# A retention block's group norm: the head mean inside the turning matmul, squares on ScalarE, and operands left in PSUM

## The chip, the cores and the metric

The kernel runs on all eight cores of one Trainium2 chip. Each batch row is given to two cores, which share no work: both compute the row's attention and FFN, and each finishes one half of the tokens. The metric is the device time of the slowest core, in microseconds (us). The engines are called TensorE (PE in the rows; PEld its weight loads), VectorE (DVE), ScalarE (ACT), GpSimd (POOL) and SyncE (SP).

## What is computed

The whole is a decoder layer: two retention layers with an FFN each, then a quantized mixing product and a gated MLP. The change is in the retention part alone. Of the reference it is this, per layer `i`:

```python
def group_norm(y, g, b):                       # over each head's 64 values
    yh = y.reshape(b_, s, HEADS, HEAD)
    yh = (yh - mean(yh)) * rsqrt(var(yh) + EPS)
    return yh.reshape(y.shape) * g + b
xn = layer_norm(x)
q, k, v = xn @ Wq, xn @ Wk, xn @ Wv            # 8 heads of 64
scores = einsum('bnhd,bmhd->bhnm', q, k) * D   # D: causal, decaying
y = group_norm(einsum('bhnm,bmhd->bnhd', scores, v))
ret = (silu(xn @ Wg) * y) @ Wo + x
```

512 tokens, 512 features, 8 heads, 2048 hidden features in the FFN; the values are fp32, and each product is made of high and low parts.

## The kernel before

**Tiling.** A layer's attention is cut in 8 items: a chunk of two heads (128 features) and a half of the tokens (256), in the order of `ITEMS`: (0,0), (1,0), (0,1), (1,1), (2,0), (3,0), (2,1), (3,1) as (chunk, half). The 8 FFN items of the layer follow, with chunks of 512 hidden features. An item is numbered `n` over both layers and `i` within its layer. Every product is three matmuls (high by high, high by low, low by high), `split_product` at lines 189 to 194, so most matmuls stand at L192 to L194.

**Order.** Each engine has its own program, written by hand: `attn_item` and `ffn_item` stand once for each engine, and semaphores connect them. An engine works strictly in the order written. Around one item it goes like this.

- TensorE: `kv_rows` (keys and values as rows into bank 0), the q role, `values(n - 1)` (scores by values of the item before, in items 1 to 6), `key_turn`, `attn_out(n - 2)` in two parts, `sum_turn(n - 1)` between them (it turns y back to rows and adds its high and low halves, by a product with `ident_stacked`, L425), `scores(n)` (L382), `key_state` where the half is 0, the gate role, `turn_back(n - 1)` (L432). In the last item `attn_out` comes right behind `kv_rows`, and `sum_turn`, `ln_turn` and `values(n)` come behind the scores. In the first FFN item `attn_out`, `sum_turn` and `turn_back` of the last attention items stand between the four `ffn_head` products.
- ScalarE: it copies keys and values out of bank 0 (L820), makes the high parts (`q_hi`, `v_hi`, `kr_hi`, `k_hi`, `diag_hi`), copies y (`y_copy`, L815), applies silu to the gate, the affine part of the group norm (`y_affine`, L800) and the gate's high part (`gated_hi`, L807).
- VectorE: `v_decayed` (L1137), the low parts of q and k, the group norm's statistics (`y_stats` at L1077 to L1084: four `bn_stats`, four `bn_aggr`, one addition), `y_centre` (L1090), the two maskings (`mask_scores`, L1116), `y_scale` (L1096), the low part of the scores, weight splits, the `gate` (L1100) and `gated_low` (L1104). Low parts are all made by `low` at L992, so they are told apart by their tiles.
- GpSimd: the low parts of v, of the keys as rows and of the second masked scores (`diag_low`, L1515), the powers of the norms (L1490, L1495), and in items 0, 3, 4 and 7 half of a weight chunk's split (`split_in`, L1486 and L1509).

The operands of `v_decayed`, `y_scale`, `gate` and `gated_low` all lie in SBUF. The scores of a half against itself are two blocks of 128 keys by 256 queries; of the second block the first 128 queries lie before the keys, and the mask sets them to zero.

Of the kernel before, what the change touches and what calls it, by code (L numbers as in the profile page):

```python
# [41 lines left out]
MASKS = 5  # L42
# [16 lines left out]
kv_copied q_hi q_low k_hi k_low kr_hi kr_low v_decayed v_hi v_low st_sum st_hi st_low masked diag_hi diag_low diag_low_pool g_silu  # L59
y_copied y_stats y_aggr y_eps y_pow y_centred y_normed y_affine y_gated gated_hi gated_low a_added  # L60
# [13 lines left out]
def decoder_kernel(nc, x, wa_attn, wb_attn, wa_ffn, wb_ffn, params, b2, consts, decay,  # L74
# [6 lines left out]
    with ExitStack() as ctx:  # L81
# [23 lines left out]
        kv = sb("kv_rows", [P, 2, HT, 2, P], f32)  # L105
# [5 lines left out]
        gt = sb("y_gate", [P, HALF], f32)  # L111
# [6 lines left out]
        mask = sb("causal", [P, HT * HALF], f32)  # L118
# [14 lines left out]
        ystats = sb("y_stats", [P, 4, 6], f32)  # L133
        ymv = sb("y_mean_var", [P, 4, 2], f32)
# [12 lines left out]
        S_diag = attn_area[:, 3072:5120].rearrange("p (r s n) -> p r s n", r=2, s=2)  # L147
# [3 lines left out]
        masked = nc.alloc_sbuf_tensor_at("masked_scores", [P, 2, 2 * HALF], f32, offset=attn_at + 4 * 6144)  # L151
# [99 lines left out]
        def _(sp):  # L251
# [23 lines left out]
            for dst, src in ((dec[:, :, :, :, :].rearrange("p a b c d -> p (a b c d)"), decay),  # L275
                             (ident2[:, :], consts[:, P:P + HEAD]), (mask[:, :], consts[:, P + HEAD:]),
# [24 lines left out]
        def _(pe):  # L301
# [47 lines left out]
            def key_turn(n):  # L349

                pe.wait_ge(s["kv_copied"], n + 1)
                for t in range(HT):
                    mm = pe.transpose(bank[0][:, t * P:(t + 1) * P], kv[:, n % 2, t, 0, :], ident[:, :])
                mm.then_inc(s["a_kturned"], 1)
# [17 lines left out]
            def scores(n):  # L372
# [14 lines left out]
            def values(n):  # L387
# [11 lines left out]
                for r in range(2):  # L399
# [5 lines left out]
                    for t in range(HT):  # L405
                        cols = slice(t * HALF, (t + 1) * HALF)
                        if t:
                            pe.matmul(o[0:HEAD, :], vH[:, n % 2, t, r, 0, :], S_diag[:, r, 1, cols], start=False, stop=False)
                        mm = pe.matmul(o, vH[:, n % 2, t, r, :, :].rearrange("p s n -> p (s n)"), S_diag[:, r, 0, cols],
# [41 lines left out]
            def attn_item(l, i):  # L451
# [34 lines left out]
                if n:  # L486
                    pe.wait_ge(s["masked"], 2 * n)
# [1179 lines left out]
```

## Time and profile before

| | before |
|---|---|
| median of 3 runs (lowest to highest) | 582.23 us (580.76 to 582.4) |
| span of the profiled execution, slowest core | 582.6 us |
| spans of its eight cores | 575.0 to 582.6 us |
| TensorE busy | 504.8 us (87%) |
| its weight loads | 454.8 us (78%) |
| VectorE busy | 437.1 us (75%) |
| GpSimd busy | 249.0 us (43%) |
| ScalarE busy | 208.1 us (36%) |
| DMA, mean rate | 81 GB/s |
| chain of work that ended last | TensorE 49%, VectorE 24%, issue 13%, GpSimd 6%, ScalarE 5% |

A row of the timeline gives the start and the length in us, the engine, the line, the operation, what it writes and reads, how many such instructions are merged, and in brackets how long the engine stood idle before it and what ended that. A row of the windows gives, for a stretch of the span, the busy time and the number of instructions of each engine, and the granted clock of TensorE as a share of 2.4 GHz.

### The profile page before, as it was taken

What the parts mean: (1) busy time and instruction counts of PE and PEld (TensorE: products, weight loads), DVE (VectorE), ACT (ScalarE), POOL (GpSimd) and SP (SyncE); (2) the same over time, 40 slices, a digit from 0 to 9 for tenths busy, and PEclk for the clock granted to TensorE, in tenths of its full rate; (3) what the DMA queues carried; (4) which work ended last, traced back from release to release, by engine and by line L of the source; (5) the groups of instructions that cost most, each with busy time, mean ns of one, the idle gap of its engine ahead of it and who ended that gap; (6) DMA issues with size and microseconds to landing.
All of it is one profiled execution on the core that took longest, in us unless ns stands there. A gap on an engine that the chain in (4) does not pass through costs nothing.

```text
span 582.6 us, 8705 instructions; the slowest of 8 cores (575.0 to 582.6 us)
## 1 busy us (share of the span) xinstructions
PE 504.8 (87%) x3400; PEld 454.8 (78%) x3400; DVE 437.1 (75%) x725; ACT 208.1 (36%) x375; POOL 249.0 (43%) x181
## 2 busy tenths in 40 slices
PE   1699889859999999998898869999995664999997
PEld 0688789758898997987897768999984533999995
DVE  6688797997847456798778978669567877388883
ACT  2345235326332223543344353343222522142320
POOL 4434552562256154225624632454333601337551
PEclk9999789988999999998899889999997776799999
DMA  8403201410342010022005073212121020037630
GB/s 240 150 2 109 74 1 34 184 74 0 145 145 91 19 70 5 1 91 91 1 2 217 1 254 145 72 73 109 37 73 38 0 72 1 1 108 210 171 91 37
DMA packets 10201, 47.14 MB, mean 81 GB/s; under 512 B 1712, under 2 KB 1840, under 8 KB 5808
## 3 DMA queue, kind: packets, MB, share of 16 engines
q1 hardware_dynamic: 9872, 46.49, 24.3%
q8 instruction: 27, 0.44, 0.3%
q10 hardware_dynamic: 288, 0.09, 0.1%
q14 instruction: 14, 0.11, 0.1%
HBM read 46.05 MB, written 0.52 MB: 80 GB/s over the span
## 4 chain that ended last, share of the span: by engine, by line
PE 49%; DVE 24%; issue 13%; POOL 6%; ACT 5%; DMA 1%; SPq 0%; POOLq 0%; DVEq 0%; ACTq 0%
PE bank L192 14%; PE bank L193 14%; PE bank L194 14%; DVE v_decayed_rows L1137 3%; POOL w_in L1509 2%; DVE masked_scores L1116 2%; DVE resid L1110 2%; DVE x_rows L1031 2%; DVE y_gate L1100 2%; POOL ffn_hidden L1486 2%; DMA raw_in<-wa_attn_dram 1%; PE bank L425 1%; POOL w_in L1486 1%; PE bank L382 1%; DVE stats L1018 1%
## 5 line engine op out<-in xcount | busy, mean ns | idle before, releaser
L192 PE MATMUL bank<-x_turned,w_in 128*128 128x256 f32 x528 | 156.4, 296 | 1.0 <-ACT x_turned L967 1.0
L193 PE MATMUL bank<-x_turned,w_in 128*128 128x256 f32 x528 | 154.2, 292 | 0.0
L194 PE MATMUL bank<-x_turned,w_in 128*128 128x256 f32 x528 | 153.6, 291 | 0.0
L192 PEld LDWEIGHTS bank<-x_turned,w_in 128*128 128x128 f32 x528 | 106.2, 201 | 3.1 <-ACT x_turned L967 1.4
L193 PEld LDWEIGHTS bank<-x_turned,w_in 128*128 128x128 f32 x528 | 106.4, 202 | 0.8
L194 PEld LDWEIGHTS bank<-x_turned,w_in 128*128 128x128 f32 x528 | 106.1, 201 | 0.0
L1486 POOL TENSOR_TENSOR ffn_hidden<-hidden,one 128x512 fp32r<-128x512 f32 x41 | 50.0, 1224 | 111.8 <-ACT hidden L888 71.8
L992 DVE TENSOR_TENSOR ffn_hidden<-hidden,ffn_hidden 128x512 fp32r<-128x512 f32 x41 | 56.2, 1382 | 41.7 <-POOL ffn_hidden L1486 41.7
L1509 POOL TENSOR_TENSOR w_in<-raw_in,w_in 128x1024 fp32r<-128x1024 f32 x25 | 65.5, 2618 | 2.0
L192 PE MATMUL bank<-w_out,ffn_hidden 128*128 128x512 f32 x164 | 64.7, 394 | 0.0
L193 PE MATMUL bank<-w_out,ffn_hidden 128*128 128x512 f32 x164 | 64.1, 391 | 0.0
L194 PE MATMUL bank<-w_out,ffn_hidden 128*128 128x512 f32 x164 | 63.9, 390 | 0.0
L1110 DVE TENSOR_TENSOR resid<-resid,bank 128x512 f32<-128x512 f32 x64 | 42.9, 680 | 23.2 <-PE bank L194 23.2
L888 ACT ACTIVATE hidden<-bank,params 128x256 f32<-128x256 f32 x64 | 30.2, 474 | 72.6 <-PE bank L194 72.5
L1486 POOL TENSOR_TENSOR w_in<-raw_in,one 128x1024 fp32r<-128x1024 f32 x25 | 48.7, 1949 | 0.0
L992 DVE TENSOR_TENSOR w_in<-raw_in,w_in 128x1024 fp32r<-128x1024 f32 x23 | 41.2, 1790 | 1.8 <-ACT w_in L777 1.7
L1515 POOL TENSOR_TENSOR attn_work<-masked_scores,attn_work 128x512 fp32r<-128x512 f32 x16 | 21.9, 1367 | 48.2 <-ACT attn_work L850 48.2
L192 PE MATMUL bank<-w_in,x_turned 128*128 128x256 f32 x128 | 38.5, 301 | 4.3 <-DVE x_turned L992 4.1
L850 ACT ACTIVATE attn_work<-masked_scores 128x512 fp32r<-128x512 f32 x32 | 20.1, 630 | 58.0 <-DVE masked_scores L1116 57.9
L783 ACT ACTIVATE w_out<-raw_out 128x1024 fp32r<-128x1024 f32 (+2 forms) x25 | 29.9, 1197 | 26.1 <-PE bank L194 26.1
L1495 POOL TENSOR_TENSOR rstd<-var_eps,minus_half 128x2 f32<-128x2 f32 (+1 forms) x17 | 11.6, 685 | 59.6 <-DVE var_eps L1026 59.6
L193 PE MATMUL bank<-w_in,x_turned 128*128 128x256 f32 x128 | 37.1, 290 | 0.0
(198 smaller groups left out, 1039.1 us busy)
## 6 DMA issues: line engine op xcount, KB each, us to landing
raw_in<-wa_mlp_dram SPq DMA_DIRECT2D x9, 1024.0 KB, 7.4
raw_in<-wa_attn_dram SPq DMA_DIRECT2D x8, 1024.0 KB, 5.2
raw_in<-wa_ffn_dram SPq DMA_DIRECT2D x8, 1024.0 KB, 7.1
raw_out<-wb_ffn_dram SPq DMA_DIRECT2D x8, 1024.0 KB, 4.9
raw_out<-wb_mlp_dram SPq DMA_DIRECT2D x9, 512.0 KB, 3.9
raw_out<-wb_attn_dram SPq DMA_DIRECT2D x8, 256.0 KB, 2.7
quant_area_attn<-quant_w_dram SPq DMA_DIRECT2D x1, 1024.0 KB, 4.8
quant_area_attn<-x_rows_dram SPq DMA_DIRECT2D x1, 1024.0 KB, 8.9
```

The costliest lines, as they stand in the source:

```text
L192: pe.matmul(out_, wh, vh, start=start, stop=False)
L193: pe.matmul(out_, wh, vl, start=False, stop=False)
L194: return pe.matmul(out_, wl, vh, start=False, stop=stop)
L783: act.activation(WB[:, g % 2, 0, 0:n], rawB[:, g % 2, 0:n], ACT.Copy).then_inc(s["wb_hi"], 1)
L850: act.activation(S_diag[:, r, 0, :], masked[:, r, :], ACT.Copy).then_inc(s["diag_hi"], 1)
L888: act.activation(hid[:, ft, :], bank[ft][:, 0:HALF], ACT.Gelu_apprx_tanh, bias=b1[:, l * CHUNKS + c, ft:ft + 1]).then_inc(s["f_gelu"], 1)
L992: return dve.tensor_tensor(dst, full, f(hi), ALU.subtract)
L1110: dve.tensor_tensor(resid(h)[:, t, :], resid(h)[:, t, :], bank[6 + t][:, :], ALU.add).then_inc(s[added], 1)
L1137: dve.tensor_tensor(vdec[:, :, :, :], kv[:, n % 2, :, 1, :].rearrange("p t (r n) -> p t r n", r=2), dec[:, c, 0, HT * h:HT * (h + 1), :].u ...
L1486: return pool.tensor_tensor(hi, full, one[:, 0:1].to_broadcast([P, n]), ALU.mult)
L1509: pool.tensor_tensor(WA[:, g % 2, 1, 0:WSPLIT], rawA[:, g % 2, 0:WSPLIT], f(WA[:, g % 2, 0, 0:WSPLIT]), ALU.subtract).then_inc(s["wa_lo_po ...
L1515: pool.tensor_tensor(S_diag[:, 1, 1, :], masked[:, 1, :], f(S_diag[:, 1, 0, :]), ALU.subtract).then_inc(s["diag_low_pool"], 1)
```

## The change

- `sum_turn` multiplies with `centre`, which is `ident_stacked` less 1/64 everywhere, so that its result has the head's mean taken out. `centre` is made once, by one VectorE instruction in the first item. `y_centre` and the `bn_stats` and `bn_aggr` go.
- ScalarE squares that result (`y_square`) into `y_squares`; VectorE sums the squares (`y_sum`) and scales and adds the epsilon in one small instruction. `y_scale` reads the product's result from PSUM.
- The affine part is written to the free half of bank 5 (`gated_f`), the gate multiplies it there, and both parts of the gated values are read from there. `sum_turn` therefore waits for `gated_low` of the item before, where it waited for `y_affine`.
- ScalarE copies only the keys out of bank 0. `v_decayed` reads the values from the bank, and `key_turn`, which writes the bank, waits for it.
- Of the second score block only the 128 queries that are not masked out are computed: scores, mask, high and low parts and the product with the values work on 384 columns instead of 512. The first of the two maskings is done in place in PSUM; the next scores and the third `ffn_head` wait for the low part that reads it (`diag_low`).

```diff
                 for j in range(HT):
-                    keys = slice(j * P, (j + 1) * P)
+                    keys, rest = slice(j * P, (j + 1) * P), slice(j * P, HALF)
                     ...
-                            mm = pe.matmul(bank[2 + r][:, j * HALF:(j + 1) * HALF], kT[rows, n % 2, kp, keys], qT[rows, n % 2, qp, :],
+                            mm = pe.matmul(bank[2 + r][:, j * HALF:HALF + j * P], kT[rows, n % 2, kp, keys], qT[rows, n % 2, qp, rest],
...
-                        mm = pe.matmul(o, vH[:, n % 2, t, r, :, :].rearrange("p s n -> p (s n)"), S_diag[:, r, 0, cols],
+                        mm = pe.matmul(o[:, rest], vH[:, n % 2, t, r, :, :].rearrange("p s n -> p (s n)"), S_diag[:, r, 0, cols],
...
             def key_turn(n):
-                pe.wait_ge(s["kv_copied"], n + 1)
+                pe.wait_ge(s["v_decayed"], n + 1)
...
             def sum_turn(n):
                 pe.wait_ge(s["y_copied"], n + 1)
                 if n:
-                    pe.wait_ge(s["y_affine"], n)
+                    pe.wait_ge(s["gated_low"], n)
                 else:
-                    pe.wait_ge(s["masks_loaded"], 16 * MASKS)
+                    pe.wait_ge(s["centre_set"], 1)
                 ...
-                        mm = pe.matmul(bank[5][:, at_:at_ + HEAD], yT[:, r, t * P:(t + 1) * P], ident2[:, :], start=True, stop=True)
+                        mm = pe.matmul(bank[5][:, at_:at_ + HEAD], yT[:, r, t * P:(t + 1) * P], centre[:, :], start=True, stop=True)
...
                 if n:
                     pe.wait_ge(s["masked"], 2 * n)
+                    pe.wait_ge(s["diag_low"], n)
                 scores(n)
...
-                act.activation(gt[:, :], bank[5][:, 0:HALF], ACT.Identity, scale=gn[:, 0, lc:lc + 1],
+                act.activation(gated_f, bank[5][:, 0:HALF], ACT.Identity, scale=gn[:, 0, lc:lc + 1],
...
+            def y_square(n):
+                act.wait_ge(s["a_summed"], n + 1)
+                act.activation(ysq[:, :, :].rearrange("p j n -> p (j n)"), bank[5][:, 0:HALF], ACT.Square).then_inc(s["y_squared"], 1)
...
             def attn_item(l, i):                                  # ScalarE
-                act.activation(kv[:, n % 2, :, :, :].rearrange("p t r n -> p (t r n)"), bank[0][:, :], ACT.Copy).then_inc(s["kv_copied"], 1)
+                act.activation(krow[:, n % 2, :, :], kv_bank[:, :, 0, :], ACT.Copy).then_inc(s["k_copied"], 1)
                 ...
+                if 1 <= i < NI - 1:
+                    y_square(n - 1)
                 diag_hi(0)
                 if i == NI - 1:
                     diag_hi(1)
+                    y_square(n - 1)
                     ln_affine(2 * l + 1, 0, ATTN_LN_BANKS)
...
             def ffn_item(l, i):                                   # ScalarE, behind the second Gelu
+                    if i == 0 and ft == 1:
+                        y_square(n)
...
+            def y_sum(n):
+                dve.wait_ge(s["y_squared"], n + 1)
+                dve.tensor_reduce(yss[:, :], ysq[:, :, :], AX.X, ALU.add).then_inc(s["y_summed"], 1)
+                dve.wait_ge(s["y_summed"], n + 1)
+                dve.scalar_tensor_tensor(out=yve[:, :], in0=yss[:, :], scalar=1.0 / HEAD, ...)
...
             def y_scale(n):
                 dve.wait_ge(s["y_pow"], n + 1)
-                dve.wait_ge(s["y_centred"], n + 1)
-                dve.tensor_tensor(yrows, yrows, yrs[:, :].unsqueeze(2).to_broadcast([P, 4, HEAD]), ALU.mult).then_inc(s["y_normed"], 1)
+                dve.tensor_tensor(yn[:, :, :].rearrange("p t (r n) -> p (t r) n", r=2),
+                                  bank[5][:, 0:HALF].rearrange("p (j n) -> p j n", n=HEAD),
+                                  yrs[:, :].unsqueeze(2).to_broadcast([P, 4, HEAD]), ALU.mult).then_inc(s["y_normed"], 1)
...
-                dve.tensor_tensor(gt[:, :], gt[:, :], sg[:, n % 2, :], ALU.mult).then_inc(s["y_gated"], 1)
+                dve.tensor_tensor(gated_f, gated_f, sg[:, n % 2, :], ALU.mult).then_inc(s["y_gated"], 1)
...
-                dve.tensor_tensor(vdec[:, :, :, :], kv[:, n % 2, :, 1, :].rearrange("p t (r n) -> p t r n", r=2),
+                dve.tensor_tensor(vdec[:, :, :, :], kv_bank[:, :, 1, :].rearrange("p t (r n) -> p t r n", r=2),
                                   dec[:, c, 0, HT * h:HT * (h + 1), :].unsqueeze(3).to_broadcast([P, HT, 2, HEAD]),
                                   ALU.mult).then_inc(s["v_decayed"], 1)
+                if n == 0:
+                    dve.tensor_scalar(centre[:, :], ident2[:, :], -1.0 / HEAD, None, ALU.add).then_inc(s["centre_set"], 1)
```

## Rows read from the trace of the kernel before

**Rows 1.** The list of cores: span and mean granted TensorE clock of two.

```profile
core 0: 575.0 us, clock 0.943
...
core 5: 582.6 us, clock 0.935
```

**Rows 2.** TensorE's timeline on core 5, layer 0: instructions that had to wait.

```profile
26.42 0.96 PE L382 MATMUL bank<-attn_work 64*128 64x256 f32 x12 [2.48 <-DVE attn_work L992]
...
48.69 0.47 PE L192 MATMUL bank<-w_out,y_gated_parts 128*128 128x512 f32 x1 [0.81 <-issue]
...
62.38 1.66 PE L425 MATMUL bank<-ident_stacked,y_parts 128*128 128x64 f32 x8 [1.66 <-ACT y_parts L815]
...
78.25 1.10 PE L425 MATMUL bank<-ident_stacked,y_parts 128*128 128x64 f32 x8 [1.61 <-ACT y_parts L815]
...
111.71 0.47 PE L192 MATMUL bank<-w_out,y_gated_parts 128*128 128x512 f32 x1 [2.00 <-issue]
...
117.94 0.97 PE L382 MATMUL bank<-attn_work 64*128 64x256 f32 x12 [1.56 <-DVE attn_work L992]
...
121.03 1.97 PE L318 MATMUL bank<-ident,x_rows 128*128 128x128 f32 x8 [1.09 <-DVE x_rows L1031]
...
130.31 0.44 PE L432 MATMUL bank<-ident,y_rows 128*128 128x128 f32 x2 [3.68 <-DVE y_rows L1096]
```

**Rows 3.** Windows, core 5: PE, PEld, DVE, ACT, POOL busy, PEclk, DMA share, GB/s.

```profile
64.00:66.00 2.00, 2.00 (x10) 1.25 (x11) 1.86 (x11) 0.00 (x0) 0.61 (x1) 0.50 0.71 250
```

**Rows 4.** ScalarE's timeline on core 5: the copies that begin items 3 and 5.

```profile
57.18 0.58 ACT L820 ACTIVATE kv_rows<-bank 128x512 f32<-128x512 f32 x1
...
87.73 0.58 ACT L820 ACTIVATE kv_rows<-bank 128x512 f32<-128x512 f32 x1
```

**Rows 5.** The same two copies on core 0.

```profile
57.34 0.58 ACT L820 ACTIVATE kv_rows<-bank 128x512 f32<-128x512 f32 x1
...
84.22 0.58 ACT L820 ACTIVATE kv_rows<-bank 128x512 f32<-128x512 f32 x1
```

**Rows 6.** VectorE's timeline on core 5 around the start of item 3.

```profile
55.34 1.48 DVE L1100 TENSOR_TENSOR y_gate<-y_gate,gate_silu 128x256 f32<-128x256 f32 x1
...
58.78 2.61 DVE L1137 TENSOR_TENSOR v_decayed_rows<-kv_rows,decays 128x256 f32<-128x256 f32 x1
```

**Rows 7.** GpSimd's timeline on core 5 in the same stretch.

```profile
58.66 2.45 POOL L1509 TENSOR_TENSOR w_in<-raw_in,w_in 128x1024 fp32r<-128x1024 f32 x1
```

**Rows 8.** All instructions of a line: count, ns (min/median/max), first and last start, form.

```profile
L1137 DVE TENSOR_TENSOR v_decayed_rows<-kv_rows,decays x16: 407/426/2614, 23.0 to 319.7; 128x256 f32<-128x256 f32 x16
...
L1090 DVE TENSOR_TENSOR y_rows<-bank,y_mean_var x16: 409/417/418, 39.9 to 346.8; 128x256 f32<-128x256 f32 x16
...
L1116 DVE TENSOR_TENSOR masked_scores<-bank,causal x32: 673/684/692, 31.0 to 329.7; 128x512 f32<-128x512 f32 x32
```

**Rows 9.** VectorE's timeline on core 5 at the end of item 7.

```profile
127.70 2.55 DVE L1096 TENSOR_TENSOR y_rows<-y_rows,y_rstd 128x256 f32<-128x256 f32 x1
...
130.63 0.69 DVE L992 TENSOR_TENSOR x_turned<-x_affine,x_turned 128x512 fp32r<-128x512 f32 x1
```

**Rows 10.** GpSimd's timeline on core 5 at the end of item 7.

```profile
122.92 1.28 POOL L1515 TENSOR_TENSOR attn_work<-masked_scores,attn_work 128x512 fp32r<-128x512 f32 x1 [2.68 <-ACT attn_work L850]
...
127.31 2.67 POOL L1509 TENSOR_TENSOR w_in<-raw_in,w_in 128x1024 fp32r<-128x1024 f32 x1
```

**Rows 11.** ScalarE's timeline on core 5 in the first FFN item.

```profile
132.29 1.28 ACT L888 ACT_TABLE_LOAD   x1
...
136.66 1.91 ACT L783 ACTIVATE w_out<-raw_out 128x2048 fp32r<-128x2048 f32 x1 [1.17 <-PE bank L194]
```

**Rows 12.** TensorE's timeline on core 5, MLP: 256-column matmuls, then 24 of 8 columns.

```profile
500.75 0.28 PE L194 MATMUL bank<-x_turned,w_in 128*128 128x256 f32 x1
...
502.91 0.28 PE L194 MATMUL bank<-x_turned,w_in 128*128 128x256 f32 x1
...
505.52 0.25 PE L194 MATMUL bank<-router,x_turned 128*128 128x8 f32 x1
```

More of the change, by code:

```diff
@@ L41 @@
 CONSTS = 2
-MASKS = 5
+MASKS = 6
+SCORED = 384
 WSPLIT = 1024
@@ L58 @@
 a_kv a_kturned a_q a_g a_state a_diag a_values a_summed a_turned a_out
-kv_copied q_hi q_low k_hi k_low kr_hi kr_low v_decayed v_hi v_low st_sum st_hi st_low masked diag_hi diag_low diag_low_pool g_silu
-y_copied y_stats y_aggr y_eps y_pow y_centred y_normed y_affine y_gated gated_hi gated_low a_added
+k_copied q_hi q_low k_hi k_low kr_hi kr_low v_decayed v_hi v_low st_sum st_hi st_low masked diag_hi diag_low diag_low_pool g_silu centre_set
+y_copied y_squared y_summed y_eps y_pow y_normed y_affine y_gated gated_hi gated_low a_added
 f_head f_gelu f_hi f_low f_out f_added b2_added
@@ L117, in decoder_kernel @@
         ident2 = sb("ident_stacked", [P, HEAD], f32)
-        mask = sb("causal", [P, HT * HALF], f32)
+        centre = sb("centre_stacked", [P, HEAD], f32)
+        mask = sb("causal", [P, SCORED], f32)
         prm = sb("params", [P, 56], f32)
@@ L542, in ffn_item @@
                     if i == 0:
-                        pe.wait_ge(*((s["k_low"], n + 1), (s["g_silu"], n + 1), (s["masked"], 2 * n + 1), (s["masked"], 2 * n + 2))[ft])
+                        pe.wait_ge(*((s["k_low"], n + 1), (s["g_silu"], n + 1), (s["diag_low"], n + 1), (s["masked"], 2 * n + 2))[ft])
                     ffn_head(l, i, ft)
@@ L806, in gated_hi @@
                     act.wait_ge(s["a_out"], HT * (n - 1))
-                act.activation(gated[:, n % 2, 0, :], gt[:, :], ACT.Copy).then_inc(s["gated_hi"], 1)
+                act.activation(gated[:, n % 2, 0, :], gated_f, ACT.Copy).then_inc(s["gated_hi"], 1)
             def k_hi(n):
@@ L849, in diag_hi @@
                     act.wait_ge(s["masked"], 2 * n + r + 1)
-                    act.activation(S_diag[:, r, 0, :], masked[:, r, :], ACT.Copy).then_inc(s["diag_hi"], 1)
+                    act.activation(S_diag[:, r, 0, :], masked[:, :] if r else bank[2][:, 0:SCORED], ACT.Copy).then_inc(s["diag_hi"], 1)
                 def gate_silu():
@@ L1102, in gated_low @@
             def gated_low(n):
                 dve.wait_ge(s["gated_hi"], n + 1)
-                low(gated[:, n % 2, 1, :], gt[:, :], gated[:, n % 2, 0, :]).then_inc(s["gated_low"], 1)
+                low(gated[:, n % 2, 1, :], gated_f, gated[:, n % 2, 0, :]).then_inc(s["gated_low"], 1)
             def add_out(n, out_sig, added, part=range(HT)):
@@ L1115, in mask_scores @@
                     dve.wait_ge(s["diag_low_pool"], n)
-                dve.tensor_tensor(masked[:, r, :], bank[2 + r][:, :], mask[:, :], ALU.mult).then_inc(s["masked"], 1)
+                scores = bank[2 + r][:, 0:SCORED]
+                dve.tensor_tensor(masked[:, :] if r else scores, scores, mask[:, :], ALU.mult).then_inc(s["masked"], 1)
             def sum_state(n):
@@ L1183, in attn_item @@
                 dve.wait_ge(s["diag_hi"], 2 * n + 1)
-                low(S_diag[:, 0, 1, :], masked[:, 0, :], S_diag[:, 0, 0, :]).then_inc(s["diag_low"], 1)
+                low(S_diag[:, 0, 1, :], bank[2][:, 0:SCORED], S_diag[:, 0, 0, :]).then_inc(s["diag_low"], 1)
                 if i == NI - 1:
+                    y_sum(n - 1)
                     ln_split(2 * l + 1, 0, (0,))
```

58 lines of the change are left out of this document (22 added, 36 removed).

## The prediction, made before the change was run

> **What bounds the kernel now.** I read four views in this order. The list of cores says which core sets the time: core 5, 582.6 us, 7.6 us more than core 0 at a lower mean clock [rows 1]. The sum below is made on core 5's execution; the median of the runs is 582.23, so the two may be read as one (0.4 us apart), and the result is rounded to the microsecond.
>
> The page says that TensorE is busy 87% of the span and VectorE 75%, so I asked next where TensorE is *not* busy. Its timeline, with only the instructions that had to wait, gives one list per layer [rows 2]: 0.81 us in item 2, 1.66 in item 3, 1.61 in item 4, then 2.00, 1.56 and 1.09 in item 7, 3.68 at the end of item 7. That is 12.4 us; layer 1 repeats each of the seven to 0.02 us, some 208 us later. Layer 0 has 2.48 us more in item 0. Items 5 and 6 have none above 0.3: there TensorE is the bound, and VectorE's load costs nothing.
>
> The third view is the clock. After the waits of items 3 and 4 the granted clock is 0.50, the lower level (1.2 GHz), as in [rows 3]; TensorE had just stood still. Core 0 has the same two waits in layer 0 and keeps 2.4 GHz; from the start of item 3 to that of item 5 core 5 needs 87.73 - 57.18 = 30.55 us [rows 4], core 0 84.22 - 57.34 = 26.88 [rows 5]. So the lower clock costs core 5 3.7 us there, once in each layer.
>
> The fourth view, the engines' timelines, says what those waits are. In item 3 VectorE does the gate in 1.48 us and v_decayed in 2.61 [rows 6], while GpSimd splits weights (L1509, 58.66 to 61.11) [rows 7]. Undisturbed, v_decayed takes 0.426 us in the median, and 2.614 at worst [rows 8]. Each of the long ones ends just after a GpSimd instruction ends: VectorE is held for it. It happens where both inputs lie in SBUF. The same-sized y_centre, with one input in PSUM, has 409 to 418 ns over all 16, whatever GpSimd does, and the masking of 512 columns, also from PSUM, 673 to 692 [rows 8].
>
> **The change, part by part.**
>
> *Values, gate and scaling read from PSUM.* v_decayed, y_scale, gate and gated_low get one PSUM input, so by [rows 8] each takes 0.42 us. In item 3 the gate starts no earlier than 55.34 [rows 6] (it follows ScalarE's y_affine, which follows TensorE), but then runs 0.42, gated_hi 0.42, gated_low 0.42, and ends near 56.6, before the k copy of item 3 at 57.18 [rows 4]. v_decayed then ends near 58.1 instead of 61.4. Behind it on ScalarE stand v_hi and y_copy, for which the product with ident_stacked waits [rows 2]; now y_copy waits for TensorE's own values(2), and of 1.66 and 1.61 us some 0.1 each stays: **-3.1 a layer**. With these waits the fall of the clock goes: **-3.7 a layer** on core 5, nothing on core 0 in layer 0.
>
> In item 7 the projection waits 2.00 us for gated_low(5), which a held gate and a held low part delay as in item 3; both become 0.42, and TensorE comes later than that: **-2.0**. Then q_low and k_low stand behind v_decayed, two additions and the statistics. TensorE would arrive 2.0 us earlier, and v_decayed no longer costs 2.6: about 0.1 of the 1.56 is left, **-1.45**. The 1.09 before ln_turn stays (+0.1): x_rows is untouched and still waits for GpSimd.
>
> The 3.68 is y_scale: 2.55 us against GpSimd's L1509 [rows 9, 10]. It becomes 0.42, so turn_back comes early. But what is late next is the second ln_split, whose cast and subtraction are both untouched and lie against the same GpSimd weight split (2.67 us of it in [rows 10]). From ln_turn at 121.03 [rows 2] to the end of the second split at 131.32 [rows 9] are 10.3 us. After, diag_low on GpSimd is 0.3 shorter (384 of 512 columns of 1.28 us [rows 10]), the two masks 0.13 each (128 columns at the (684 - 417)/256 = 1.04 ns of [rows 8]), the hold of the first split may go by 0.2 or 0.3, and the rest of that chain is the same: **-1.0**, not -3.7.
>
> *The mean from the matmul, squares from ScalarE.* centre has the size of ident_stacked: no cost. Four bn_stats, four bn_aggr and y_centre leave VectorE, a reduction of 256 columns and a small instruction come. VectorE gets lighter where it is not the bound, so I count nothing. What it can cost is a queue: y_square stands on ScalarE behind k_hi, and in item 1 behind ln_affine and a split_out too. There the sums come later than bn_stats did, and what the shorter masks give is lost again: the 0.81 of item 2 stays and gets, as an estimate, **+0.2**. In the first FFN item it stands behind the 1.91 us split_out and a Gelu [rows 11]: VectorE's weight split and y_scale come after it, and turn_back comes, as an estimate, **+0.2** later. In the other items nothing long stands there.
>
> *The k copy.* ScalarE copies 256 columns instead of 512. key_turn now waits for v_decayed; in items 1 to 6 the values of the item before lie between, in 0 and 7 a whole role product (twelve matmuls of 0.12 [rows 12], 1.4 us), against 0.8 for copy and v_decayed. In item 0 of layer 0 v_decayed escapes the hold, but the new centre instruction, both sides in SBUF, may take it over; of the 2.48 I take 0.6, and 0.6 more for the shorter masks (0.26) and diag_low (0.3) behind it: **-1.2 once**.
>
> *The masked-out block.* Ten matmuls an item shrink from 256 to 128 columns. No row has that form. Bounds: eighteen matmuls of 256 columns take 2.16 us from start to start, 0.12 each, and the 24 of 8 columns behind them 2.61, still 0.11 each [rows 12], so with a fresh weight load width gives nearly nothing, 0.01 each; in proportion to the columns it would be 0.06 each, 0.6 an item. From the other side: nothing excludes that narrow fp32r matmuls run at a lower rate; a dearer one is a rival below. I take 0.08 an item, the 8-column row being the nearest in kind, in six items: **-0.5 a layer**.
>
> *Waits added.* The product with centre waits for gated_low of the item before, which attn_out ahead of it already waits for; scores wait for diag_low, which values ahead of them wait for. Free.
>
> *Writes to PSUM by VectorE and ScalarE* (mask, gate, y_affine) have no row. Half their time again, 0.2 us on three instructions, would be covered by the slack of items 2 to 6; up to 1 us a layer in item 7. I take nothing and keep 2 us for the range.
>
> Here a rule speaks against the change. Reads from PSUM cost the 417 ns of y_centre, and reads from SBUF the 426 of v_decayed [rows 8]. The Trainium skill ("VectorE: DVE Perf Modes", the section on the trn2 errata) gives a PSUM source 120 fixed cycles and an SBUF source 58, 65 ns more an instruction. By that rule five instructions in 16 items would take 5 us more on VectorE, and the sum would be 564 if all lay on the path; the trace does not agree.
>
> **The sum.** Per layer -3.1 -3.7 -2.0 -1.45 +0.1 -1.0 +0.2 +0.2 -0.5 = -11.2; two layers -22.5, and -1.2 once: 582.6 - 23.7 = **559 us**. Core 0, without the clock term in layer 0 and with a third of it in layer 1, comes from 575.0 to about 558, so no core is left behind.
>
> **The rivals.** (a) *Narrow matmuls are dear.* If 128 columns take as long as 512 would in proportion (twice the 0.12 of 256, 0.24), the four of values cost 0.12 more each and the three pairs of scores about as much: 0.8 an item in 14 items without other slack, some 11 us: 570. No row speaks for it, none of that width against. (b) *The other side: Square needs a table of its own.* Copy and Identity run under Silu's and Gelu's table without a load in this trace, Square has no row. A load takes 1.28 us [rows 11]; two for each of 16 squares are 41 us on ScalarE. If all lay on the path: 600, slower than before; it decides from 24 of the 41 on. The Trainium skill ("ScalarE: Activation LUTs", section on table sets) says that cheap functions such as copy and identity are in every set, and asks to batch by set; no run here shows it for Square. (c) *One SBUF input is still held*, so that the change frees nothing: the masks, the lighter item 0 and half of item 7 leave 3 us, 580. [rows 8] speak against it: 16 and 32 instructions without one long. (d) *The Squares' queue costs more*: 3 us a layer, 565. (e) *Item 7 opens up*: if the second split wins its place ahead of GpSimd, 3 us a layer and the columns' proportion, 549.
>
> **How the numbers follow.** 559: 0.66; (a) 0.10; (b) 0.04; (c) 0.04; (d) 0.09; (e) 0.07. The range, 550 to 570, takes in (a) and (d) and most of (e), and the 2 us of the PSUM writes. A measurement here can tell 0.3%, 1.7 us. Slower needs (b) or a wait that I don't see: 0.06; the same, 0.02; faster 0.92.
>
> **What would show it.** In the profile after: v_decayed, gate, gated_low and y_scale without one over 0.5 us; no wait over 0.3 in items 3 and 4, the clock 1.00 there on all cores, cores within 4 us of each other; the projection of item 7 without a wait; in its place a wait of the first FFN product for x_turned; the 0.81 of item 2 still there. A table load ahead of Square, or scores spaced wider than before, would prove me wrong.

## The result, and the profile after

The changed kernel takes **559.23 us** in the median (555.18 to 560.77) against 582.32 beside it: a ratio of 0.959 with an interval of 0.956 to 0.963. The forecast was 559. That agreement is better than the steps behind it: two groups of terms missed by several us each, in opposite directions, so that the closeness is luck. Executions in which a die ran at a lower granted clock and took longer stand in no median here.

The profiled execution has a span of 557.8 us on its slowest core, and the cores differ by 7.6 us, as they did before. Two lines of its list of cores (span, mean granted clock):

```profile
core 4: 550.2 us, clock 0.947
...
core 6: 557.8 us, clock 0.945
```

First what the change was to do. The view of all instructions of a line answers to [rows 8] (count, ns min/median/max, first and last start, form; core 6):

```profile
L1142 DVE TENSOR_TENSOR v_decayed_rows<-bank,decays x16: 408/424/427, 23.0 to 296.2; 128x256 f32<-128x256 f32 x16
L1104 DVE TENSOR_TENSOR bank<-bank,gate_silu x16: 419/420/433, 46.5 to 327.0; 128x256 f32<-128x256 f32 x16
L1098 DVE TENSOR_TENSOR y_rows<-bank,y_rstd x16: 417/425/426, 41.1 to 324.6; 128x256 f32<-128x256 f32 x16
L1121 DVE TENSOR_TENSOR bank<-bank,causal x16: 554/559/567, 30.4 to 303.9; 128x384 f32<-128x384 f32 x16
L1121 DVE TENSOR_TENSOR masked_scores<-bank,causal x16: 544/548/559, 31.5 to 304.3; 128x384 f32<-128x384 f32 x16
L1496 POOL TENSOR_TENSOR y_rstd<-y_var_eps,minus_half x16: 1006/1007/1930, 40.0 to 322.6; 128x4 f32<-128x4 f32 x16
```

The maxima are what to read: v_decayed had 2614 at worst and has 427, and gate and y_scale never exceed 433. A mask written to PSUM takes 559 ns, one written to SBUF 548: the writes to PSUM cost about 10 ns. The last row is the power that the group norm takes on GpSimd; it becomes important below.

Then where TensorE waits: its timeline on core 6, layer 0, with the instructions that had to wait (as in [rows 2]):

```profile
26.17 0.90 PE L386 MATMUL bank<-attn_work 64*128 64x256 f32 x12 [1.95 <-DVE attn_work L1006]
...
35.15 0.44 PE L357 MATMUL bank<-ident,k_rows 128*128 128x128 f32 x2 [0.73 <-DVE v_decayed_rows L1142]
...
41.59 0.44 PE L436 MATMUL bank<-ident,y_rows 128*128 128x128 f32 x2 [1.15 <-DVE y_rows L1098]
...
104.65 0.91 PE L386 MATMUL bank<-attn_work 64*128 64x256 f32 x12 [0.82 <-DVE attn_work L1006]
...
107.74 0.48 PE L322 MATMUL bank<-ident,x_rows 128*128 128x128 f32 x1 [1.15 <-DVE x_rows L1045]
...
116.78 0.35 PE L195 MATMUL bank<-x_turned,w_in 128*128 128x256 f32 x1 [2.94 <-DVE x_turned L1006]
...
127.87 0.44 PE L436 MATMUL bank<-ident,y_rows 128*128 128x128 f32 x2 [2.05 <-DVE y_rows L1098]
...
131.82 0.47 PE L195 MATMUL bank<-w_out,y_gated_parts 128*128 128x512 f32 x1 [0.64 <-issue]
```

Nothing above 0.2 us stands between 42 and 104: the waits of 0.81, 1.66 and 1.61 are gone, and so is the 2.00 of item 7. The granted clock is 1.00 in items 1 to 6 of both layers on all eight cores, where core 5 had 0.78 and 0.88 in items 3 and 4; one window shows it (columns as in [rows 3]):

```profile
60.00:75.00 15.00, 15.00 (x127) 13.82 (x127) 11.38 (x25) 6.56 (x15) 10.42 (x8) 1.00 0.20 71
```

In place of the old waits stand 1.15 us ahead of turn_back in item 1, 2.94 ahead of the first FFN product, and 2.05 and 0.64 in the first FFN item, where the old kernel had this one:

```profile
141.37 0.44 PE L432 MATMUL bank<-ident,y_rows 128*128 128x128 f32 x2 [1.05 <-DVE y_rows L1096]
```

The same by stages. An item begins with ScalarE's copy out of bank 0 (as in [rows 4]), the first FFN item with its first Gelu, the second with the fifth, the MLP with the last. Slowest core of each, us:

| stretch | before, core 5, layer 0 / 1 | after, core 6, layer 0 / 1 | difference, both | forecast, both |
|---|---|---|---|---|
| items 0 and 1 | 23.5 / 24.4 | 22.7 / 24.8 | -0.4 | -1.2 |
| item 2 | 11.4 / 11.4 | 10.7 / 10.7 | -1.4 | +0.2 |
| items 3 and 4 | 30.6 / 30.5 | 22.2 / 22.2 | -16.6 | -13.9 |
| items 5 and 6 | 22.2 / 22.2 | 21.3 / 21.3 | -1.8 | -0.3 |
| item 7 and first FFN item | 33.5 / 33.5 | 31.1 / 32.1 | -3.8 | -8.3 |
| other FFN items | 163.7 (sum) | 163.7 | +0.1 | 0 |
| MLP and end | 153.3 | 152.2 | -1.1 | 0 |

(The forecast's columns are spread over items 2 to 6, its +0.2 of the squares' queue stands at item 2. Differences are rounded last; they add up to 25.1, and the first item began 0.3 later.) Items 2 to 6 gave 5.8 us more than forecast, item 7 with the FFN's beginning 4.5 less. The MLP's 1.1 us belongs to no part of the change, and is less than the cores of the old kernel differ there (151.0 to 153.3 us).

### The profile page after: what moved, and what is told of

Read it like the earlier page. It is cut to its first block, busy times and chain, and to the rows that moved or that the text cites. A ratio compares the mean times of both kernels' runs of the same rounds, so it can differ in the third digit from the quotient of the medians.

```text
span 557.8 us, 8593 instructions; the slowest of 8 cores (550.2 to 557.8 us)
## 1 busy us (share of the span) xinstructions
PE 492.4 (88%) x3400; PEld 447.4 (80%) x3400; DVE 391.8 (70%) x598; ACT 205.7 (37%) x391; POOL 243.1 (44%) x181
## 4 chain that ended last, share of the span: by engine, by line
PE 63%; DVE 14%; issue 11%; POOL 8%; ACT 4%; DMA 1%; POOLq 0%; DVEq 0%; ACTq 0%
PE bank L195 18%; PE bank L197 17%; PE bank L196 17%; DVE x_rows L1045 2%; POOL w_in L1515 2%; DVE stats L1032 2%; POOL ffn_hidden L1492 2%; PE bank L386 2%; PE bank L429 2%; POOL w_in L1492 1%; POOL rstd L1501 1%; DVE x_turned L1062 1%; POOL y_rstd L1496 1%; PE bank L413 1%; DVE x_turned L1006 1%
## 5 line engine op out<-in xcount | busy, mean ns | idle before, releaser
L1114 DVE TENSOR_TENSOR resid<-resid,bank 128x512 f32<-128x512 f32 x64 | 43.2, 681 | 25.1 <-PE bank L197 25.1
L1006 DVE TENSOR_TENSOR w_in<-raw_in,w_in 128x1024 fp32r<-128x1024 f32 x23 | 44.8, 1947 | 1.2 <-ACT w_in L782 1.1
L195 PE MATMUL bank<-w_in,x_turned 128*128 128x256 f32 x128 | 38.4, 300 | 4.3 <-DVE x_turned L1006 4.1
L196 PE MATMUL bank<-w_in,x_turned 128*128 128x256 f32 x128 | 36.9, 289 | 0.0
L197 PE MATMUL bank<-w_in,x_turned 128*128 128x256 f32 x128 | 36.9, 288 | 0.0
L1006 DVE TENSOR_TENSOR w_out<-raw_out,w_out 128x1024 fp32r<-128x1024 f32 (+2 forms) x27 | 36.5, 1351 | 0.1
```

The costliest lines, as they stand in the source:

```text
L195: pe.matmul(out_, wh, vh, start=start, stop=False)
L196: pe.matmul(out_, wh, vl, start=False, stop=False)
L197: return pe.matmul(out_, wl, vh, start=False, stop=stop)
L1006: return dve.tensor_tensor(dst, full, f(hi), ALU.subtract)
L1114: dve.tensor_tensor(resid(h)[:, t, :], resid(h)[:, t, :], bank[6 + t][:, :], ALU.add).then_inc(s[added], 1)
```

## The experiments

**1. Give VectorE the SBUF operands back (undo_reads).** Everything of the change stays but three reads.

```diff
+        kv = sb("kv_rows", [P, 2, HT, 2, P], f32)      # copied from the bank as before
+        gated_f = sb("y_gate", [P, HALF], f32)[:, :]
-        gated_f = bank[5][:, HALF:2 * HALF]
-                dve.tensor_tensor(vdec[:, :, :, :], kv_bank[:, :, 1, :] ...
+                dve.tensor_tensor(vdec[:, :, :, :], kv[:, n % 2, :, 1, :] ...
```

> The changed kernel, but keys and values are copied out of the bank together as before, v_decayed reads the copy, and the affine part, the gate and gated_low work on a tile in SBUF. Mean, squares, y_scale from PSUM and the smaller score block stay. Theory (VectorE is held by GpSimd when all its operands lie in SBUF): v_decayed takes up to 2.6 us again in items 3 and 4, the gate or its low part up to 1.5, and TensorE waits again ahead of the product with centre, 1 to 1.7 us in each of the two; items 3 and 4 together go from 22.2 to 25 us or more, with the lower clock behind the waits on some cores: 5 to 14 us in all, so 564 to 573. Rival (the lighter VectorE made the waits go): VectorE keeps its smaller load, all of these stay at 0.42, and the time stays at 559 within 2 us.

571.4 us, ratio 0.979 (0.976 to 0.983): 12 us of the 23 are lost again. Items 3 and 4 take 12.1 and 12.9 us on every core, 25.0 together. VectorE's row of v_decayed, then TensorE's waits in items 3 and 4 (core 7):

```profile
L1144 DVE TENSOR_TENSOR v_decayed_rows<-kv_rows,decays x16: 410/426/2622, 25.1 to 308.1; 128x256 f32<-128x256 f32 x16
```
```profile
63.06 0.44 PE L359 MATMUL bank<-ident,kv_rows 128*128 128x128 f32 x2 [0.97 <-DVE v_decayed_rows L1144]
...
75.13 0.44 PE L359 MATMUL bank<-ident,kv_rows 128*128 128x128 f32 x2 [0.96 <-DVE v_decayed_rows L1144]
```

The rival falls: VectorE's load is the light one of the change, and the hold is back. Two things weren't as expected. The wait now stands ahead of key_turn, which since the change waits for v_decayed, and not ahead of the product with centre. And the clock didn't fall in items 3 and 4 behind waits of 0.97; the rest of the loss is in the first two items (1.4 us) and in item 7 with the first FFN item (3 to 4 us a layer by the cores' medians), where the wait for the projection (1.25) and a longer one for the scores (1.64) are back.

**2. The one read of v_decayed in the kernel before (before_vdec).**

```diff
-                pe.wait_ge(s["kv_copied"], n + 1)
+                pe.wait_ge(s["v_decayed"], n + 1)
-                dve.tensor_tensor(vdec[:, :, :, :], kv[:, n % 2, :, 1, :] ...
+                dve.tensor_tensor(vdec[:, :, :, :], bank[0][...][:, :, 1, :] ...
```

> The kernel before with one part of the change alone: v_decayed reads the values from the bank, and the turn of the keys waits for it. VectorE has as many instructions as before. Theory: v_decayed is 0.42 us in all 16 items, the waits of 1.66 and 1.61 us ahead of the product with ident_stacked go, though gate and gated_low are still held, and the clock stays up there: 3 us a layer from the waits, up to 3.7 a layer from the clock on the slowest core, so 570 to 576 against 582. Rival (VectorE's load made the waits): nothing changes, 580 to 584, as the load is the same.

575.4 us, ratio 0.986 (0.983 to 0.989). TensorE's waits in items 3 and 4 (core 7):

```profile
64.93 0.98 PE L382 MATMUL bank<-attn_work 64*128 64x256 f32 x12 [0.34 <-DVE attn_work L992]
68.44 0.44 PE L432 MATMUL bank<-ident,y_rows 128*128 128x128 f32 x2 [0.92 <-DVE y_rows L1096]
...
81.28 0.44 PE L432 MATMUL bank<-ident,y_rows 128*128 128x128 f32 x2 [1.05 <-DVE y_rows L1096]
```

The 1.66 and 1.61 are gone, with as many instructions on VectorE as before, and items 3 and 4 take 25.4 us on every core, where core 5 had 30.6 and core 0 26.9: the clock's share of the slowest core comes back with the waits. Of the 3.3 us of the two waits only 1.5 are kept (core 0: 26.9 to 25.4), as TensorE now waits 0.9 to 1.05 us for y_scale, and a little for the low parts.

**3. Who comes first at the end of item 7 (pool_late).** In the changed kernel the stretch of item 7 and the first FFN item takes 27.4 to 28.1 us in ten of the sixteen passes (eight cores, two layers) and 29.6 to 32.1 in the other six. VectorE's and GpSimd's timelines tell them apart. Core 6, layer 0:

```profile
111.80 2.08 DVE L1062 CAST x_turned<-x_affine 128x512 fp32r<-128x512 f32 x1
113.92 2.71 DVE L1006 TENSOR_TENSOR x_turned<-x_affine,x_turned 128x512 fp32r<-128x512 f32 x1
...
111.71 1.90 POOL L1492 TENSOR_TENSOR w_in<-raw_in,one 128x1024 fp32r<-128x1024 f32 x1 [0.35 <-PE bank L197]
113.68 2.40 POOL L1515 TENSOR_TENSOR w_in<-raw_in,w_in 128x1024 fp32r<-128x1024 f32 x1
```

Core 4, layer 0:

```profile
111.80 0.42 DVE L1062 CAST x_turned<-x_affine 128x512 fp32r<-128x512 f32 x1
112.25 0.69 DVE L1006 TENSOR_TENSOR x_turned<-x_affine,x_turned 128x512 fp32r<-128x512 f32 x1
...
112.41 2.28 POOL L1492 TENSOR_TENSOR w_in<-raw_in,one 128x1024 fp32r<-128x1024 f32 x1 [1.06 <-PE bank L197]
```

The cast of the second ln_split is ready at the same moment on both. On core 6 GpSimd has begun its weight split 0.09 us earlier, and cast and subtraction take 4.8 us instead of 1.1. What lets GpSimd begin is the last gate product, which frees the weight buffer; on core 4 it ends 0.7 us later, at the lower clock, as the same window of the two shows (core 6, then core 4; columns as in [rows 3]).

```profile
111.00:113.00 2.00, 2.00 (x20) 2.00 (x19) 2.00 (x3) 0.65 (x2) 1.65 (x2) 1.00 0.09 25
```
```profile
111.00:113.00 2.00, 2.00 (x11) 2.00 (x11) 1.91 (x4) 0.65 (x2) 0.94 (x2) 0.50 0.05 16
```

So the core that is slower here needs 28.0 us for the stretch, the other 31.1. In all six long passes GpSimd begins 0.06 to 0.48 us ahead of the cast, in all ten short ones 0.15 to 0.62 us behind it. The mean granted clock of item 7 is 0.81 or 0.90 in the short passes and 0.88 to 0.96 in the long ones. The test takes the chance out:

```diff
             def ffn_item(l, i):                      # GpSimd
+                if i == 0:
+                    pool.wait_ge(s["ln_low"], KT // 2 * (4 * l + 3))
                 if i in SPLIT_IN_AT:
                     split_in(chunk_of(2 * l + 1, SPLIT_IN_AT[i]))
```

> The changed kernel, in which GpSimd waits for the second ln_split of item 7 before it begins the weight split of the first FFN item. In the profile some cores need 27.5 us from the start of item 7 to the second FFN item and some 29 to 32, where the cast and subtraction of the second ln_split take 2.1 and 2.7 us against GpSimd. Theory (a race: on the cores where TensorE leaves the weight buffer 0.7 us later, the cast is through before GpSimd begins): all eight cores need 27 to 28 us in both layers, the wait of 3 us ahead of the first FFN product is gone, the spans lie within 3 us of each other, and the median is 551 to 555. Rival (the granted clock in item 7 makes the difference): cores still differ by 2 us or more there, and the median stays at 558 to 561, GpSimd's split ending over 1 us later for nothing.

553.3 us, ratio 0.949 (0.946 to 0.951). GpSimd begins 1.22 us behind the cast, the wait of 3 us is gone in every pass, the stretch takes 25.9 to 28.0 us and the spans lie between 547.2 and 550.9. The rival falls as the cause of the 3 us, but its 2 us between cores are there: in layer 1 three cores have a granted clock of 0.81 in item 7 and need 28.0 us, the other five have 1.00 and need 25.9.

**4. The same wait in the kernel before (before_pool_late).**

```diff
             def ffn_item(l, i):                      # GpSimd, kernel before
+                if i == 0:
+                    pool.wait_ge(s["ln_low"], KT // 2 * (4 * l + 3))
```

> The kernel before, with GpSimd's weight split of the first FFN item behind the second ln_split and nothing else. Theory (that split is what item 7's end waits for, in the old kernel by way of y_scale): y_scale takes 0.42 us instead of 2.55, both halves of the second ln_split 0.42 and 0.69, the wait of 3.68 us ahead of turn_back goes, and item 7 with the first FFN item falls from 32.4 to 33.6 us to 29 or 30 on every core: 3 to 4 us a layer, 575 to 577 against 583. Rival (the split that comes 3 us later is late for the second FFN item, or TensorE waits next for the gate): the second FFN item grows by 2 us or more, 579 to 583.

573.8 us, ratio 0.985 (0.982 to 0.987). y_scale takes 0.42, the 3.68 is gone, the stretch takes 28.8 to 31.1 us on all cores, and the second FFN item doesn't grow (14.5). That is more than the 575 to 577 expected: one line of waiting gives two fifths of what the whole change gives.

**5. The statistics back on VectorE (bn_back).**

```diff
-                dve.wait_ge(s["y_squared"], n + 1)
-                dve.tensor_reduce(yss[:, :], ysq[:, :, :], AX.X, ALU.add) ...
+                dve.wait_ge(s["a_summed"], n + 1)
+                for j in range(4):
+                    ins = dve.bn_stats(ystats[:, j, :], bank[5][:, j * HEAD:(j + 1) * HEAD])
...
-                    y_square(n - 1)                  # and ScalarE's two other places
```

> The changed kernel with the statistics back on VectorE: bn_stats and bn_aggr read the product's result from PSUM, and ScalarE makes no squares. Theory (the square's place in ScalarE's queue costs): in the first FFN item the statistics begin 1.5 us earlier, turn_back's wait of 2.05 us falls under 1.0, attn_out's 0.64 behind it goes; item 1 as it is within 0.5 us; elsewhere VectorE's extra 0.6 us an item is hidden: 1.5 to 3 us less in all, 556 to 558. Rival (the power of the norm on GpSimd is slow there, 1.93 against 1.01 us, because VectorE's weight split begins just ahead of it, wherever the statistics come from): the power stays at 1.9 us, turn_back still waits about 1.0, and the time stays at 558 to 560.

557.9 us, ratio 0.956 (0.954 to 0.959): 1 us less at most, within the intervals. The stages say more. Item 1 is 1.0 us shorter and items 3 and 4 together 0.7 longer; in the first FFN item turn_back waits 0.87 instead of 2.05, though the power on GpSimd keeps its 1.93, as the rival said it would. So ScalarE's squares save VectorE time in items 3 and 4 and cost more than that where they stand behind other work. Item 1 I had expected unchanged, which was wrong: turn_back's wait there is gone.

**6. The squares further ahead (square_early, square_again).**

```diff
-                    ln_affine(2 * l, 1, ATTN_LN_BANKS)                # item 1
+                    ln_affine(2 * l, 1, ATTN_LN_BANKS, range(2))
+                    y_square(n - 1)
+                    ln_affine(2 * l, 1, ATTN_LN_BANKS, range(2, KT))
...
-                        split_out(chunk_of(2 * l + 1, SPLIT_OUT_FFN[i]))   # behind the first Gelu
                     if i == 0 and ft == 1:
                         y_square(n)
+                        split_out(chunk_of(2 * l + 1, SPLIT_OUT_FFN[i]))
```

In the changed kernel the first FFN item shows why: ScalarE's timeline on core 6.

```profile
122.16 1.92 ACT L788 ACTIVATE w_out<-raw_out 128x2048 fp32r<-128x2048 f32 x1 [1.54 <-PE bank L197]
123.98 0.45 ACT L900 ACTIVATE hidden<-bank,params 128x256 f32<-128x256 f32 x1
124.33 0.38 ACT L824 ACTIVATE y_squares<-bank 128x256 f32<-128x256 f32 x1
```

> pool_late with ScalarE's squares further ahead in its queue: in item 1 between the second and third of the four ln_affine, in the first FFN item ahead of the split_out (which now stands behind the second Gelu). Theory (the place in ScalarE's queue is what makes turn_back wait there): in item 1 its wait of 1.15 and 1.01 us goes, 1.0 us a layer; in the first FFN item the sums begin 1.5 us earlier and its wait falls from 2.27 to 0.7 us or less: 550 to 551 against the 553.3 of pool_late. Rival (what is moved behind the square is late instead: ln_affine for the second half's products, split_out and two Gelus for the first FFN product's output): item 2 or the second FFN item grows by as much, 553 to 554.

The same kernel again:

> square_early once more, as its first time rests on two values: 544 to 546.

545.3 us, ratio 0.935 (0.933 to 0.938). Item 1 loses 1.2 us a layer, the first FFN item 1.4, item 2 and the second FFN item don't grow. What is left of turn_back's wait in the first FFN item (core 7 of the first run):

```profile
121.39 0.44 PE L436 MATMUL bank<-ident,y_rows 128*128 128x128 f32 x2 [0.67 <-DVE y_rows L1100]
```

That is the theory's wait; the time fell by 8 us where 2 or 3 were expected. 5.4 of them are these two stages; the others, between 1 and 2 us in item 7 of single cores and 1 in the MLP, came with no edit there. Those of item 7 go with the clock: in both kernels it takes 15.7 us at a granted clock of 1.00, 16.4 to 16.7 at 0.90 and 17.8 at 0.81. Why it fell on other cores is open, and so is the MLP's part.

**7. y_scale ahead of VectorE's weight split (scale_first).**

```diff
                     y_sum(n)
+                    y_scale(n)
                     split_in(chunk_of(2 * l + 1, SPLIT_IN_AT[i]))
-                    y_scale(n)
```

> pool_late with one exchange on VectorE in the first FFN item: y_scale comes ahead of the weight split instead of behind it. Theory (GpSimd's power of the norm, 1.93 us there against 1.01 in item 7, is held by that weight split, as y_centre no longer stands between them): the power takes 0.7 to 1.1 us, y_scale begins 0.9 to 1.2 us earlier, turn_back's wait falls from 2.27 to 1.1 to 1.4 us, about 1 us a layer: 551 to 552.5 against 553.3. Rival (the power is slow there by itself, or the split is then late for the second FFN item): the power stays at 1.9, or the second FFN item grows by what the first gains: 553 to 554.

551.4 and 552.6 us: two values give no interval, so the stages have to decide. GpSimd's power on core 2, and what TensorE waits for next:

```profile
120.96 1.01 POOL L1496 TENSOR_TENSOR y_rstd<-y_var_eps,minus_half 128x4 f32<-128x4 f32 x1 [3.59 <-DVE y_var_eps L1092]
```
```profile
122.48 0.44 PE L436 MATMUL bank<-ident,y_rows 128*128 128x128 f32 x2 [1.35 <-DVE y_rows L1098]
124.11 0.54 PE L195 MATMUL bank<-x_turned,w_in 128*128 128x256 f32 x1 [1.19 <-DVE w_in L1006]
```

Both were right: the power takes 1.01 instead of 1.93, so it was the split that held it, and turn_back waits 0.9 us less; but the split is then late, and the next product waits 1.19 for it. First and second FFN item together take 0.5 us more than in pool_late (medians of the cores).

**8. The width of the ten matmuls (wide_block).**

```diff
-   pe.matmul(bank[2 + r][:, j * HALF:HALF + j * P], ..., qT[rows, n % 2, qp, rest], ...
+   pe.matmul(bank[2 + r][:, j * HALF:(j + 1) * HALF], ..., qT[rows, n % 2, qp, :], ...
-                        cols, rest = slice(t * HALF, HALF + t * P), slice(t * P, HALF)
+                        cols, rest = slice(t * P, t * P + HALF), slice(0, HALF)
```

> pool_late with the ten matmuls of an item 256 columns wide again, in the scores and in the product of scores and values; mask, high and low parts stay at 384 columns, so that the second block is multiplied with other queries and the layers' values differ from the reference from there on. Theory from the spacing (0.06 us where a 128-column matmul of 64 rows of keys stands alone, 0.14 for two scores against 0.152): items 5 and 6 are 0.16 us longer, 1.3 us a layer at most: 554 to 556 against 553.3. First rival, from the prediction's term (width gives 0.01 each): 553.5 or less, 0.1 an item. Second rival, in proportion to the columns: 0.6 an item, 558 or more. If narrow matmuls were dear, it would be under 553.

Items 3 to 6 take 11.01, 11.49, 11.24 and 10.35 us against 10.87, 11.35, 11.10 and 10.20 in pool_late (medians of the cores, layer 0): 0.14 an item, for ten matmuls. The whole, 551.9 us with a ratio of 0.947 (0.944 to 0.951), is no longer than pool_late's; a difference of 1 us is less than these runs can tell. By the expectation a time under 553 would have spoken for dear narrow matmuls; the four items, each longer by 0.14 on all cores, say the opposite. So narrow matmuls aren't dear, and width does matter a little.

**9. All moves together, with centre made early (all_five).**

```diff
+                if n == 0:                            # ahead of v_decayed
+                    dve.wait_ge(s["masks_loaded"], 16 * MASKS)
+                    dve.tensor_scalar(centre[:, :], ident2[:, :], -1.0 / HEAD, None, ALU.add) ...
...                                                    # with experiments 3, 6 and 7
```

> All moves together: GpSimd's split of the first FFN item behind the second ln_split, the squares further ahead in ScalarE's queue in item 1 and in the first FFN item, y_scale ahead of VectorE's weight split there, and centre made ahead of v_decayed in the first item, before GpSimd's split can hold it (2.00 us in the changed kernel). Theory (each wait goes by itself): 553.3 less 1.0 a layer in item 1, 2 a layer in the first FFN item, 0.5 for centre once: 546 to 548. Rival (the gains are not additive, the waits behind are next: ln_turn, the second FFN item): 549 to 552.

544.8 us, ratio 0.935 (0.932 to 0.938): no better than experiment 6. The first FFN item takes 8.7 to 8.9 us, 8.6 to 8.8 there, so with the squares early y_scale's move gains nothing. In the first item centre takes 0.19 us instead of 2.00, and on five of the eight cores the item is 2 us longer, the first two items together 1.6 (22.8 against 21.2). VectorE, GpSimd and TensorE on core 0:

```profile
25.57 1.37 DVE L1008 TENSOR_TENSOR w_in<-raw_in,w_in 128x1024 fp32r<-128x1024 f32 x1 [0.83 <-ACT w_in L782]
...
25.80 1.71 POOL L1535 TENSOR_TENSOR attn_work<-k_rows,attn_work 128x256 fp32r<-128x256 f32 x1
...
27.66 1.20 PE L373 MATMUL bank<-attn_work 128*128 128x256 f32 x4 [1.86 <-POOL attn_work L1535]
```

VectorE reaches its weight split 0.23 us ahead of GpSimd's low part of the keys, holds it for a microsecond, and TensorE waits 1.86 for that. The move of centre is not the cause. The same happens with centre late and held, as on core 1 in experiment 3 (VectorE, then GpSimd):

```profile
23.09 2.34 DVE L1146 TENSOR_SCALAR centre_stacked<-ident_stacked 128x64 f32<-128x64 f32 x1
...
26.02 1.22 DVE L1006 TENSOR_TENSOR w_in<-raw_in,w_in 128x1024 fp32r<-128x1024 f32 x1
...
26.03 1.78 POOL L1534 TENSOR_TENSOR attn_work<-k_rows,attn_work 128x256 fp32r<-128x256 f32 x1
```

In the changed kernel and experiments 3 and 5 to 10 the first item takes 9.8 to 10.3 us where GpSimd begins the second half of its own split up to 0.58 us behind the copy that begins the item, and 11.2 to 12.2 from 0.61 us on, wherever centre stands. What sets that beginning wasn't tested. Nor does it set this time: the five cores have spans of 539.1 to 540.5 us, the other three 541.9 to 542.7.

**10. GpSimd's other split behind x_rows (rows_first).** With experiments 3 and 6:

```diff
                     norm_pow("ln", 2 * (2 * l + 1) + 1)
+                    pool.wait_ge(s["ln_rows"], 4 * l + 4)
                     split_in_rest(chunk_of(2 * l, SPLIT_IN_AT[i]))
```

> square_early, and in item 7 GpSimd's other split (the rest of a weight chunk, 2.35 us) waits for x_rows instead of holding it. Theory (the same hold: x_rows takes 3.0 us there, 1.0 in item 1): x_rows takes 1.0, ln_turn's wait of 1.15 us goes, the masks come 2 us earlier, GpSimd fills the 2.3 us in which it now waits for the masked scores: 1 to 1.5 us a layer, 542 to 543. Rival (the split then lies against the masks' low part and the first ln_split, or delays the low part of the second score block): the gain is given back behind, 544 to 546.

**542.7 us**, ratio 0.931 (0.929 to 0.933), the fastest of all. VectorE on core 1:

```profile
106.25 1.00 DVE L1047 TENSOR_SCALAR x_rows<-resid,mean_var,rstd 128x512 f32<-128x512 f32 x2 [0.15 <-POOL rstd L1503]
```

x_rows takes 1.00 instead of 3.03 us, ln_turn doesn't wait, and item 7 takes 14.5 us in all sixteen passes, where experiment 6 had 15.7 to 17.8. All eight cores keep a granted clock of 1.00 through item 7 in both layers.

## Why the prediction was right, and where it wasn't

**The reads from PSUM: right, and undersized by a sixth.** Experiments 1 and 2 show the mechanism from both sides. The clock term (3.7 a layer on the slowest core) came out as forecast: core 0, which kept its clock in layer 0, went from 26.88 to 22.19 us there. That is 4.7 without any clock, where I had 3.1 for the waits and 0.2 for the columns. Some 0.6 of the rest is what a list of waits above 0.3 us leaves out: turn_back waited in items 3 to 5 for y_scale with only 0.1 us in the column of idle time, and from the start of the gate product to that of the next item's first product it was 1.89 us before and 1.58 after (core 0, item 5; 0.3 in items 3 and 4 too). About half a us is assigned to nothing. Experiment 5 shuts out the lighter VectorE once more: with the statistics back on it and the reads kept, the time doesn't grow.

**The columns: undersized.** The step was "width gives nearly nothing", 0.08 us an item from the 8-column row. Experiment 8 measured 0.14.

**Item 2: the right sum in the wrong place.** "The 0.81 of item 2 stays and gets +0.2": it went, and 1.15 and 1.01 us stand ahead of turn_back in item 1. It is the square behind ln_affine and the split_out, as I had written; experiment 6 takes it away.

**Item 7's scores: wrong.** "About 0.1 of the 1.56 is left": 0.82 is left. I counted twice. TensorE does come to its projection earlier, but the two additions on VectorE that stand ahead of q_low wait for that same projection. From its start to the scores were 6.23 us [rows 2] and are 5.36 (99.29 to 104.65); only this 0.87 is gain.

**A new wait that was called free.** key_turn's wait for v_decayed was to be covered by the values of the item before. In item 1 of layer 0 TensorE waits 0.73 us there, on all eight cores; VectorE comes to v_decayed behind x_rows.

**The second ln_split: the right wait, and not a fixed one.** The step "the rest of that chain is the same: -1.0" named the place, and on six of sixteen passes TensorE waits there, up to 3.37 us. On ten it doesn't: that was rival (e), which I took for another outcome of the whole, at 0.07. It is decided anew in each pass, by 0.06 to 0.62 us, and the slowest core decides the time. The step's parts add up to 0.8 or 0.9, and from ln_turn to the end of the second split, 10.3 us before, are 8.9 on core 6 (107.74 to 116.63) and 5.2 on core 4. "Cores within 4 us of each other" failed for the same reason.

**The first FFN item: wrong by the most.** "+0.2" for the squares' queue was 1.0 ahead of turn_back (2.05 against 1.05) and 0.64 behind it. The place was right, the split_out, but I had no row for what follows: y_centre, which the change removes, stood between the statistics and VectorE's weight split, and the short power on GpSimd began under its cover. Now the split begins first and holds it:

```profile
125.27 1.22 DVE L1006 TENSOR_TENSOR w_in<-raw_in,w_in 128x1024 fp32r<-128x1024 f32 x1
...
125.43 1.93 POOL L1496 TENSOR_TENSOR y_rstd<-y_var_eps,minus_half 128x4 f32<-128x4 f32 x1 [9.35 <-DVE y_var_eps L1092]
```

(VectorE, then GpSimd, core 6; experiment 7 is its proof.) I had asked who holds VectorE, and never whom VectorE holds. The clock was missing here too: of the six long passes one took 10.4 us in this item at a granted clock of 1.00, four 11.8 or 11.9 at 0.91 to 0.94, and the slowest core in layer 1 13.2 at 0.76.

**The rivals.** (a) narrow matmuls aren't dear (experiment 8). (b) No table is loaded for Square: eight loads stand in both kernels, none at L824. (c) fell with the first view above. (d) came nearest: its 3 us a layer stand against 1.2 in item 1 and 1.4 in the first FFN item (experiment 6), where the forecast had 0.4. (e) came true in ten passes, but not on the slowest core; by its own terms (6 us, and 0.52 for the columns in twelve items) its price was 547, not 549.

The rule that I weighed, an estimate of 65 ns more from PSUM worked out from the Trainium skill ("VectorE: DVE Perf Modes", section on the trn2 errata), doesn't hold here: v_decayed takes 424 ns from PSUM and took 426 from SBUF [rows 8].

The holds themselves go as the Trainium skill says ("SBUF — State Buffer", section "Who interferes with whom"): an instruction of VectorE with two inputs in SBUF, or a copy or scaling in a fast mode, shares ports with GpSimd, and whichever begins first keeps them for its whole length. This case agrees in both directions, with the cast of 0.42 us that took 2.08 and the power of 1.01 that took 1.93.

## What to carry to other kernels

When a hold by another engine is removed, list every pair of instructions of the two engines that meet later, in both directions, with the times by which they miss each other; a margin of a few tenths of a us is no margin, and eight cores will show both outcomes. A wait that puts such a pair in the right order can be the cheapest edit there is: one here gave 6 us on top of the change, and 9 in the old kernel without it. And look for what a removed instruction covered: y_centre cost 0.42 us off the path, and its absence cost about 0.9 on it.

## What was not expected of the hardware

A lower clock of TensorE made a stretch shorter: at half the clock the gate product on core 4 ended 0.7 us later, GpSimd's split began behind VectorE's cast, and the stretch took 28.0 us instead of core 6's 31.1. And around the same wait of 1.15 us ahead of ln_turn the granted clock fell to 0.50 in one pass and stayed at 1.00 in another of the same run (experiment 3, layer 1, cores 0 and 1), item 7 taking 17.8 and 15.7 us; where that wait was removed (experiment 10), every pass took 14.5.
